# First two heads' query products reordered by operand, first weight block in two halves, other banks for LN1

**Profile.** How to read it: one execution, slowest core, us unless ns; L and a number is a source line. 1 busy time by engine, 2 the same in 40 slices (tenths; PEclk the granted TensorE clock), 3 DMA queues, 4 the chain that set the end, 5 groups by cost and what they waited for, 6 DMA issues and landing times.

```text
span 1831.6 us, 31570 instructions
## 1 busy us (share of the span) xinstructions
PE 1789.5 (98%) x11740; PEld 1639.8 (90%) x11740; DVE 1333.4 (73%) x2404; ACT 857.9 (47%) x1314; POOL 833.1 (45%) x462
## 2 busy tenths in 40 slices
PE   7999999999999999999999999999999999998987
PEld 6889999999999999998999999999999999996765
DVE  2257777877777877777877787777787777777566
ACT  3445545354545454545545453545453545444332
POOL 3424435263636263635635253636253635345452
PEclk9999999999999999999999999999999999998998
DMA  4610102010102020102322020202010100102410
GB/s 155 242 46 18 51 0 67 0 67 0 67 0 67 0 67 0 28 29 88 113 86 68 0 67 0 67 0 67 0 67 0 39 28 22 46 1 86 158 62 20
DMA packets 21816, 91.26 MB, mean 50 GB/s; under 512 B 2947, under 2 KB 2947, under 8 KB 19213
## 3 DMA queue, kind: packets, MB, share of 16 engines
q1 hardware_dynamic: 21773, 90.67, 14.4%
HBM read 82.40 MB, written 8.26 MB: 49 GB/s over the span
## 4 chain that ended last, share of the span: by engine, by line
PE 91%; DVE 5%; ACT 2%; DMA 1%; POOL 1%; issue 1%; SPq 0%; DVEq 0%; ACTq 0%
PE banks L1062 26%; PE banks L1063 26%; PE banks L1064 26%; PE banks L1152 9%; PE banks L1154 4%; DMA stage<-ctx 1%; POOL wk_lo L431 1%; DVE mx L821 0%; DVE wv_lo L917 0%; DMA stage<-wq 0%; DVE qs_lo L1020 0%; DVE qo L1043 0%; DVE qo L909 0%; DVE p_sb L1038 0%; ACT qs_hi L722 0%
## 5 line engine op out<-in xcount | busy, mean ns | idle before, releaser
L469 POOL TENSOR_TENSOR pt<-p_sb,pt 125x896 fp32r<-125x896 f32 x192 | 418.9, 2182 | 331.9 <-ACT pt L618 331.9
L1062 PE MATMUL banks<-wv_hi,cx_hi 128*125 128x256 f32 x1536 | 430.7, 280 | 1.6 <-DVE v_lo L813 1.6
L1063 PE MATMUL banks<-wv_lo,cx_hi 128*125 128x256 f32 x1536 | 430.7, 280 | 0.0
L1064 PE MATMUL banks<-wv_hi,cx_lo 128*125 128x256 f32 x1536 | 430.1, 280 | 0.0
L1062 PE MATMUL banks<-cx_hi,wk_hi 128*128 128x500 f32 (+1 forms) x832 | 327.3, 393 | 9.3 <-DVE p_sb L853 8.2
L1063 PE MATMUL banks<-cx_lo,wk_hi 128*128 128x500 f32 (+1 forms) x832 | 325.4, 391 | 0.0
L1064 PE MATMUL banks<-cx_hi,wk_lo 128*128 128x500 f32 (+1 forms) x832 | 325.0, 391 | 0.0
L431 POOL TENSOR_TENSOR cx_lo<-stage,cx_hi 128x1000 fp32r<-128x1000 f32 (+2 forms) x105 | 266.4, 2557 | 59.4 <-ACT cx_hi L546 49.9
L1062 PEld LDWEIGHTS banks<-wv_hi,cx_hi 128*125 128x125 f32 x1536 | 285.1, 186 | 3.4 <-DVE v_lo L813 2.2
L1063 PEld LDWEIGHTS banks<-wv_lo,cx_hi 128*125 128x125 f32 x1536 | 284.7, 185 | 1.3
L1064 PEld LDWEIGHTS banks<-wv_hi,cx_lo 128*125 128x125 f32 x1536 | 284.7, 185 | 0.0
(11 more groups left out here) (149 smaller groups left out, 3405.3 us busy)
## 6 DMA issues: line engine op xcount, KB each, us to landing
stage<-ctx SPq DMA_DIRECT2D x96, 500.0 KB, 4.4
stage<-wq SPq DMA_DIRECT2D x8, 1024.0 KB
stage<-wo SPq DMA_DIRECT2D x8, 1024.0 KB
q_dram<-qo SPq DMA_DIRECT2D x4, 896.0 KB, 7.3
o_dram<-qo SPq DMA_DIRECT2D x4, 896.0 KB, 4.7
qo<-q_dram SPq DMA_DIRECT2D x4, 896.0 KB, 4.7
qo<-o_dram SPq DMA_DIRECT2D x4, 896.0 KB, 5.3
stage<-wk SPq DMA_DIRECT2D x2, 1024.0 KB
```

Of the source, the lines that this page charges most:

```text
L469: nc.gpsimd.tensor_tensor(third_of(pt_lo, j), third(j), third_of(pt_hi, j).bitcast(F32), ALU.subtract).then_inc(p_lo_done, 1)
L1062: nc.tensor.matmul(dst, ah, bh, start=first, stop=False)
L1063: nc.tensor.matmul(dst, ah, bl, start=False, stop=False)
L1064: return nc.tensor.matmul(dst, al, bh, start=False, stop=last)
```

**Timings so far.**

- median of 3 runs: 1833.8 us (1833.78 to 1834.19)
- profiled execution, its own time: 1833.63 us
- its span in the profile: 1831.6 us
- mean granted TensorE clock: 0.992
- TensorE matmul busy: 1789.5 us (98%), 11740 matmuls
- VectorE / ScalarE / GpSimd busy: 1333.4 (73%) / 857.9 (47%) / 833.1 us (45%)
- chain that ended last: PE 91%, DVE 5%, ACT 2%, DMA 1%, POOL 1%

**Computes.**

```python
# x (8,56,512), ctx (8,1500,512), wq (512,4096), wk/wv (512,1024), wo (4096,512)
x = x + tanh(g_xattn[0]) * attn(layernorm(x), ctx, wq, wk, wv, wo)   # LN1
x = x + tanh(g_ffn[0]) * ffn(layernorm(x), w1q, a1, b1, w3q, a3, b3, w2q, a2, b2)

def attn(query, value, wq, wk, wv, wo):
    q = (query @ wq).reshape(b, tq, 32, 128)      # the product that is reordered
    k = (value @ wk).reshape(b, tk, 8, 128)
    v = (value @ wv).reshape(b, tk, 8, 128)
    k, v = repeat(k, 4, axis=2), repeat(v, 4, axis=2)
    scores = einsum('bqhd,bkhd->bhqk', q / sqrt(128), k)
    out = einsum('bhqk,bkhd->bqhd', softmax(scores), v).reshape(b, tq, 4096)
    return out @ wo
```

**Change tried.** The first weight block is loaded by two DMAs of 512 KB each and split in two halves (two activations, two subtractions, each 128x1024 where one was 128x2048). The LN1 transposes go to banks 2, 3, 4 and 5. The 24 matmuls of the first two heads are issued in three rounds for both heads: first weight hi by x hi (each waits only for its own `xT` hi and weight half), then weight hi by x lo, then weight lo by x hi. The other 30 heads keep their order. The number of matmuls, their shapes and the bytes loaded stay as they were.

```diff
--- before.py
+++ after.py
@@ -72,6 +72,7 @@
 V_BANKS = (2, 3, 4, 5)
 
 
+LN1_BANKS = (2, 3, 4, 5)
 LN_BANKS = (6, 4, 5, 0, 7)
 LN2_ORDER = (NF, *range(NF))
 H_BANKS = ((1, 2), (3, 0), (4, 5))
@@ -238,6 +239,9 @@
         ident_zeroed = sem("ident_zeroed")
         ident_ready = sem("ident_ready")
         staged = [sem(f"staged{s}") for s in range(len(HALVES) + len(QUARTERS))]
+        half_loaded = sem("half_loaded")
+        half_hi = sem("half_hi")
+        half_lo = sem("half_lo")
         split_hi = sem("split_hi")
         split_done = sem("split_done")
         ln_step = sem("ln_step")
@@ -348,7 +352,8 @@
 
             load_x()
 
-            load(0, W4, wq[4])
+            sp.dma_start(staging(SLOT[0], 128, W4 // 2), wq[4][:, 0:W4 // 2]).then_inc(half_loaded, 16)
+            sp.dma_start(staging(SLOT[0], 128, W4)[:, W4 // 2:W4], wq[4][:, W4 // 2:W4]).then_inc(staged[SLOT[0]], 16)
             load(1, W4, wq[5])
             sp.dma_start(gates[:, 0:1], gx.partition_broadcast(128)).then_inc(small_loaded, 16)
             sp.dma_start(gates[:, 1:2], gf.partition_broadcast(128)).then_inc(small_loaded, 16)
@@ -557,9 +562,13 @@
 
             for t in range(NT):
                 layernorm_std(0, t)
-            hi_part(L_WQ[0], W4, wq_hi[0])
+            act.wait_ge(half_loaded, 16)
+            nc.scalar.activation(wq_hi[0][:, 0:W4 // 2], staging(SLOT[0], 128, W4 // 2), copy).then_inc(half_hi, 1)
+            act.wait_ge(staged[SLOT[0]], 16)
+            nc.scalar.activation(wq_hi[0][:, W4 // 2:W4], staging(SLOT[0], 128, W4)[:, W4 // 2:W4],
+                                 copy).then_inc(split_hi, 1)
             for f in range(NF):
-                take(f, xT[:, 0, f, :], banks[:, LN_BANKS[f], 0:TOK])
+                take(f, xT[:, 0, f, :], banks[:, LN1_BANKS[f], 0:TOK])
             hi_part(L_WQ[1], W4, wq_hi[1])
             for k in range(NG4):
                 for j in range(HEADS4):
@@ -790,13 +799,17 @@
                     normalise_rows(0, t - 1)
             normalise_rows(0, NT - 1)
             for f in range(NF):
-                rest(f, xT[:, 1, f, :], banks[:, LN_BANKS[f], 0:TOK], xT[:, 0, f, :], skipped=0)
-
-            for k in (0, *range(4, NG4)):
+                rest(f, xT[:, 1, f, :], banks[:, LN1_BANKS[f], 0:TOK], xT[:, 0, f, :], skipped=0)
+
+            for half, ready, done in ((0, half_hi, half_lo), (1, split_hi, split_done)):
+                c = slice(half * W4 // 2, (half + 1) * W4 // 2)
+                dve.wait_ge(ready, 1)
+                nc.vector.tensor_tensor(wq_lo[0][:, c], staging(SLOT[0], 128, W4)[:, c], wq_hi[0][:, c].bitcast(F32),
+                                        ALU.subtract).then_inc(done, 1)
+            for k in range(4, NG4):
                 n = L_WQ[k]
                 dve.wait_ge(split_hi, n + 1)
-                if n > 0:
-                    dve.wait_ge(split_done, n)
+                dve.wait_ge(split_done, n)
                 nc.vector.tensor_tensor(wq_lo[k % 2], staging(SLOT[n], 128, W4), wq_hi[k % 2].bitcast(F32),
                                         ALU.subtract).then_inc(split_done, 1)
 
@@ -1067,10 +1080,10 @@
 
                 pe.wait_ge(use_done, n - 1)
 
-            def transposes(t, order):
+            def transposes(t, order, own=LN_BANKS):
 
                 for f in order:
-                    ins = nc.tensor.transpose(banks[:, LN_BANKS[f], t * TT:(t + 1) * TT],
+                    ins = nc.tensor.transpose(banks[:, own[f], t * TT:(t + 1) * TT],
                                               xn_t[:, t, f * 128:(f + 1) * 128], ident[0:TT, 0:TT])
                     if t == NT - 1:
                         ins.then_inc(use_full, 1)
@@ -1078,13 +1091,40 @@
             pe.wait_ge(ident_ready, 1)
             for t in range(NT):
                 pe.wait_ge(xn_ready, t + 1)
-                transposes(t, range(NF))
-
-            pe.wait_ge(use_done, LN_USES)
+                transposes(t, range(NF), LN1_BANKS)
+
+            wh, wl = w4(wq_hi[0]), w4(wq_lo[0])
+            for j in range(2):
+                for f in range(NF):
+                    if j == 0:
+                        pe.wait_ge(use_hi, f + 1)
+                    if j == 0 and f == 0:
+                        pe.wait_ge(half_hi, 1)
+                    elif j == 0 and f == NF // 2:
+                        pe.wait_ge(split_hi, 1)
+                    nc.tensor.matmul(ring[j][:, 0:TOK], wh[:, f, j * D:(j + 1) * D], xT[:, 0, f, :],
+                                     start=f == 0, stop=False)
+            for j in range(2):
+                for f in range(NF):
+                    if j == 0:
+                        pe.wait_ge(use_done, f + 1)
+                    nc.tensor.matmul(ring[j][:, 0:TOK], wh[:, f, j * D:(j + 1) * D], xT[:, 1, f, :],
+                                     start=False, stop=False)
+            for j in range(2):
+                for f in range(NF):
+                    if j == 0 and f == 0:
+                        pe.wait_ge(half_lo, 1)
+                    elif j == 0 and f == NF // 2:
+                        pe.wait_ge(split_done, 1)
+                    ins = nc.tensor.matmul(ring[j][:, 0:TOK], wl[:, f, j * D:(j + 1) * D], xT[:, 0, f, :],
+                                           start=False, stop=f == NF - 1)
+                ins.then_inc(use_full, 1)
+
             for k in range(NG4):
-                pe.wait_ge(split_done, L_WQ[k] + 1)
+                if k > 0:
+                    pe.wait_ge(split_done, L_WQ[k] + 1)
                 wh, wl = w4(wq_hi[k % 2]), w4(wq_lo[k % 2])
-                for j in range(HEADS4):
+                for j in range(2 if k == 0 else 0, HEADS4):
                     n = LN_USES + k * HEADS4 + j
                     bank_free(n)
                     for f in range(NF):
```

**Effect.** Change in run time: -0.19%.

The changed kernel took 1830.37 us, median of 13 runs (1827.88 to 1832.17), beside 1833.78 us for the kernel before, median of 13 (1832.14 to 1835.2). The ratio is 0.9981 with a 95% interval of 0.9972 to 0.9989: a gain of 2.0 to 5.1 us, 3.4 us between the medians. The profiled execution took 1829.27 us (span 1827.3 us), 4.36 us less than the profiled one of before.

The account below looks back on a forecast made before the run. TensorE, 98% busy, was taken to bound the kernel. An earlier start with the slow stretch moving along gave 4.2 us, transposes counting as work up to 1 more; 4.6 taken as likeliest: 1829.2 us, range 1827.8 to 1830.9.

Parts of the forecast that it names:

- The start: First query matmul on TensorE: starts near 12.3 instead of 16.76 us, once ScalarE has copied the first of four transposed blocks.
- Nothing starves behind it: Query matmuls of heads 0 and 1: rests of x by 14.5 us, weight rests by about 16.8, needed only after sixteen matmuls.
- The halves: First weight block on VectorE: its rests take 2.28 us in two halves, done by about 16.8 us; no gain counted.
- The slow stretch moves with the start: First query matmuls: the 0.36 us pace moves along with the start; head 1 ends near 19.4 instead of 23.6 us, 4.2 earlier.
- The transposes count as work and give up to 1 us more: Ahead of the query matmuls: transposes with almost no idle behind bring the fast pace up to 2 us sooner, gaining up to 1.
- The gain carries through: Behind the first heads: semaphores counting splits and evictions release later loads, so wk rest (4.64 us) and context load (6.64) move along.
- The rival: Context load around 51.6 us keeps its absolute time, TensorE waits there, time stays 1833.5 us; chance of within 0.2%: 0.18.

**Why the prediction was right or wrong.**

The forecast was 1829.2 us, a gain of 4.6 us; the measured medians are 3.4 us apart (ratio 0.9981, 0.9972 to 0.9989) and in a second comparison of the same two kernels the ratio was 0.9977 (0.9968 to 0.9986), 4.2 us by the ratio.

The main cause of the gain: TensorE no longer waits for the last operand before its first query product. It starts at 12.24 us instead of 16.76, and since it limits the kernel almost throughout, the 4.5 us stay. With the order of the 24 matmuls put back, but every wait as fine as in the change, the third matmul waited until 16.2 us for the weight rest; the attention steps then came only 2.1 to 2.3 us earlier than before, and the ratio was 0.9992 (0.9983 to 1.0001). With the halves and the new banks alone it was 1.0002 (0.9993 to 1.0011), with the first product at 16.80 us. With the weight block whole and the reorder kept it was 0.9973 (0.9963 to 0.9983), no worse than the whole change. So the start comes from the waits for each operand block, and about half of its worth from the order that lets work go on behind them.

Point by point:

- *The start.* Said: near 12.3 us, once the first copy of a transposed block is done. Measured: 12.24 us. Right. In two further executions, of the changed kernel and of the one with the weight block whole, it was 12.69 and 12.70 us: ScalarE rounds the first weight block ahead of the copies, and its load had landed later. In all three the transposes were done before that rounding ended, so this load sets the start.
- *Nothing starves behind it.* Said: the rests of x by 14.5 us, the weight rest by 16.8 us, needed only after sixteen matmuls. Measured: 14.44 and 16.71 us, the last round begins at 18.0 us. Right.
- *The halves.* The sum took their rest at 16.8 us and gave them no gain. The whole block gives the same: ScalarE rounds it in 1.91 us, as early as both halves together, and its rest, ready at 17.1 us, is read at 17.9.
- *The slow stretch moves with the start.* Said: about 4.7 us at 0.36 us per matmul, so 4.2 us gained by head 1. Measured: thirteen matmuls start at a distance of about 0.37 us or more in both kernels, ScalarE evicts the second head (head 1), that is, copies it out of its bank, at 19.83 us instead of 24.16, 4.33 us earlier. Right, 0.1 us too small.
- *The transposes count as work and give up to 1 us more.* This is the step that failed, and it is what lifted the forecast from 4.2 to 4.6 us. The changed kernel has only 0.81 us of idle time between the transposes and the products, and yet thirteen matmuls are slow as before, and from the first product to the eviction of head 1 it took 7.59 us where it had taken 7.40. In the two further executions eleven and ten were slow and this stretch took 7.29 and 7.05 us. So the term measured -0.2, 0.1 and 0.35 us, not up to 1, and whether even that has to do with the transposes stays open, since it differs between executions that have the same work ahead. With TensorE kept busy from 1.5 us on by added transposes, the granted clock was 0.50 when the first query product began, after 1.54 us without work, and fifteen query matmuls were slow.
- *The gain carries through.* Said: the splits and loads are released by events that move along. Measured: the rest of wk moved from 46.10 to 41.86 us, the context load behind it from 51.60 to 47.36, and GpSimd's additions in the attention's 64 steps stand 4.52 us earlier at the first, 4.52 at the 29th and 4.42 at the last. Right. The rival, a context load that keeps its absolute time, is out. The 4.5 us are close to the forecast 4.6, but not by its way: 4.24 us stood there at 42 to 47 us, and where the other 0.3 us up to 142 us came from is open. That part is luck.

Why the first medians are 3.4 us apart and the traces 4.3 to 4.5 is a matter of spread: each kernel's executions differ among themselves by 3 to 5 us. The traces show two places where such differences arise. The first weight block's landing moved the start by up to 0.5 us. And in an execution of the kernel before with extra transposes in its gap, a late context load (7.93 us instead of 6.64) made TensorE wait 2.10 us instead of 0.79; shortly after, the granted clock stood at 0.51 for 3.5 us, twelve matmuls where there had been nineteen, and 2.6 us were lost in all.

Of the banks one thing is only argued: with LN1 in banks 6, 4, 5 and 0, head 0 would have to wait until bank 6, the only one that LN1 and the ring share, is read out, near 12.8 us. That variant was not run.

**What to carry to other kernels.**

Where a product is summed from several parts of split operands, order the matmuls by when each operand is ready, across several accumulators (two here), and wait for each block just ahead of its first reader. In the old order the third matmul, which needed the late operand, held all behind it until 16.2 us. Compare the ready times with the first use before halving a load: here the weight rest was ready 1.3 us ahead of its reader in halves and 0.8 us ahead in one piece. And when TensorE limits everything behind, a start that is earlier by 4.5 us in 1830 is worth 4.5 us. Read its size from the trace: a dozen executions that spread over 3 to 5 us show that there is a gain, but leave it anywhere from 2 to 5 us.

**What the runs showed of the hardware.**

The pace of the first matmuls is not visible in the granted clock of the kernel before: its windows say 1.00 from the first product on, while the first thirteen matmuls of 448 columns start 0.37 us apart and the later ones 0.20 us. 448 / 0.37 us is 1.2 columns per ns, the lower level of 1.2 GHz. In this early part the column shows it only where the engine had risen and fallen again, with the extra transposes, as 0.50 over 5.9 us. The Trainium skill ("TensorE: Matmul & The Clock Gate", "What's actually happening") says that an idle engine stands at the lower of two levels and that the number of slow matmuls differs from run to run. The traces agree with both, though the level did not fall in every idle stretch (below): it was 0.50 after those of 1.54 and 2.43 us, and in three profiles with the reorder, whose first products began at 12.70, 12.69 and 12.24 us, the slow stretch ended near 16.7, 17.15 and 17.4 us, after ten, eleven and thirteen matmuls.

The length of the idle time alone does not tell whether the level falls. After 1.54 us without work the granted clock was 0.50; the engine had been fed with small transposes, with gaps, for almost 10 us before. After 1.48 us at 883 us in the same execution, with more than 11 us of matmuls without a gap ahead, it stayed at 1.00. After 2.10 us near 60 us in another execution (0.79 us in the kernel before, where the clock stayed at 1.00), also with dense matmuls ahead, it fell to 0.51. So a wait of 2.10 us cost its own length and about 1.3 us more. Which of the idle time, the work ahead of it and the moment decides is not separated by these runs.
